# Edge attention: keys and scores as two accumulating products over all 128 output partitions, with zeros beside the weights, in place of two products side by side on 64 output partitions each

## The chip, the core and the metric

One core of a Trainium2 chip runs the whole program once. The metric is the device time of that execution in microseconds (us). The engines named below are TensorE (PE in the rows, PEld for its weight loads), VectorE (DVE), ScalarE (ACT), GpSimd (POOL) and SyncE (SP, which here only starts transfers).

## The reference, cut to what matters

The program is two layers of a graph network over 6250 nodes and 206250 edges: a five-hop propagation with a linear layer and a layer norm, and then an attention over the edges, with its output product and another layer norm. The change touches the attention alone. For each edge with source node `src` and destination `dst`:

```
x_src = x1[src]                                      # 128 values
k = ((x_src * (sh @ Wang_k.T)) @ Wlin_k) * (relu(ea @ W1k + b1k) @ W2k)   # 64 = 8 heads of 8
v = ((x_src * (sh @ Wang_v.T)) @ Wlin_v) * (relu(ea @ W1v + b1v) @ W2v)   # 128 = 8 heads of 16
alpha[h] = sum over the 8 columns of head h of  q'[dst] * k               # q' = q times Wdot
attn = softmax of alpha over the edges of one dst;  out[dst] = sum of attn * v
```

Everything in it is float32.

## The kernel before, in words

Edges lie sorted by destination. A tile is 128 edges, a group 4 tiles (512 edges). `edge_attention` walks over pairs of groups: iteration i takes group i and group N + i (N = 202), so there are 202 iterations and 8 tiles in each. Where the program says `g`, it is the group of the pair, 0 or 1.

Each engine runs its own list, in the order written out by hand, and waits on semaphores. Within iteration i:

- **POOL** gathers the 128-value rows of 8 tiles of source nodes from the table of nodes, one indirect transfer a tile, into one of three buffers `x_rows` (L2213). The gathers of a later iteration start when TensorE has turned the rows that stood in that buffer (`p_xt`).
- **PE** in this order: every fourth iteration `turn_weights` (L2269); `values` (L2300, 8 products of 128x128 by 128, for the iteration 7 earlier); `turn_x` (L2323, 8 transposes of gathered rows, for the next iteration); `radial_values` (L2310); `hidden` (L2332); `keys_and_radial` (L2290 and L2292); `scores` of the iteration before (L2279); `turn_q` (L2342); `gates` for keys (L2350); `spread_out` (L2253, 8 products); `gates` for values (L2350 again).
- **ACT** copies the turned rows to `x_t` (L2410), makes the two hidden layers (L2416, L2419), and copies the finished sums to `out_rows` (L2387) when `spread_out` is done (`p_seg`). `turn_x` and `turn_weights` write the same PSUM tile `turn_ps` and so wait for that copy (`a_out`).
- **DVE** multiplies gates with rows, `x_gk` (L2450, after `p_gk`) and `x_gv` (L2454, after `p_gv`), then the value side (L2460 to L2479), the running queries (L2491), `rkq` and `prod` of `keys` (L2501, L2506), and every fourth iteration `find_most` (L2514 to L2524), three passes over the scores.
- **SP** stores `out_rows` and loads what iteration i + 2 needs.

`ring_ps` are two PSUM tiles used in turn; the product that takes a tile waits until its last reader is done. So `values` waits for `x_gk` of the same iteration (`v_gk`).

Keys: the two groups of the pair stand on output partitions 0 to 63 and 64 to 127. `wlin_k` is 128x64, and two products with it, one for each group, write the two partition halves of a PSUM bank. Scores: `head_sum` is 128x64 for each of the 4 iterations of a batch, with ones that add the 8 columns of a head; two products, for two halves of the edges (`u`), write the two partition halves of `score_ps` and accumulate over 4 iterations.

Of the kernel before, what the change touches and what calls it, by code (L numbers as in the profile page):

```python
# [15 lines left out]
ALU = mybir.AluOpType  # L16
# [3 lines left out]
P = 128  # L20
D = 128
DQ = 64
H = 8
# [68 lines left out]
def program(nc, a, out):  # L92
# [33 lines left out]
    with ExitStack() as whole:  # L126
# [26 lines left out]
        with nc.sbuf_tensor("feats_hops", [P, NB, D], F32) as feats:  # L153
            propagate(nc, sem, a, T_bytes, crowded, 0, parts, q_first, ident, dinv_s, x_res, feats, by_block, NB, G)
            propagate_full(nc, sem, a, as_matrix(T_full), crowded, 1, in_order["feats"], ident, dinv, x_res, feats, by_block, NB, halves)
            first_layer(nc, a, sem, spent, NB, ident, x_res, feats, dinv_s, x1_table, q_first, q_place, q_table, G)
        edge_attention(nc, a, sem, spent, parts, x1_table, src_s, q_first, same_row, neg_table, keep_table, sums_table, ident,
                       fpos, G)
        last_layer(nc, a, sem, spent, sums_table, next_table, x1_table, ident, row_first, row_next, has_edges, x_res, out, NB, N, G)
# [1827 lines left out]
def edge_attention(nc, a, whole_sem, spent, parts, x1_table, src_ix, q_first, same_row, neg_table, keep_table, sums_table, ident,  # L1987
                   fpos, G):

    N = G // 2  # L1990
    BATCH = 4
# [7 lines left out]
    with ExitStack() as ctx:  # L1999
        def sb(name, shape, dt=F32):  # L2000
            return ctx.enter_context(nc.sbuf_tensor(f"e_{name}", shape, dt))

        def pair(name, shape, dt=F32):
            return [sb(f"{name}{s}", shape, dt) for s in range(2)]

        def sem(name):
            held = ctx.enter_context(nc.semaphore(f"e_{name}"))
            spent.append(held.num)
            return held
# [6 lines left out]
        w_lo = sb("w_lo", [4 * EA, 4 * D], FR)  # L2016
        stack = sb("stack", [P, 2 * D], FR)
        gate_w = sb("gate_w", [P, 4, D], FR)
        wlin_k = sb("wlin_k", [D, DQ])
        wlin_v = sb("wlin_v", [D, D])  # L2020
        b1 = [sb(f"b1_{n}", [2 * HID, 1]) for n in range(2)]
        w2k = sb("w2k", [2 * HID, 2 * DQ])
        w2v = sb("w2v", [2 * HID, D])
        ones = sb("ones", [P, 2 * H])
        by_head = sb("by_head", [P, 2 * H])
        head_sum = sb("head_sum", [P, BATCH, 8 * H])
        iota_i = sb("iota_i", [P, P], I32)
        iota = sb("iota", [P, P])

# [7 lines left out]
        x_gk = pair("x_gk", [P, 2, GE])  # L2037
# [22 lines left out]
        score_ps = ctx.enter_context(nc.psum_tensor("e_score_ps", [P, 2 * P], F32))  # L2060

        w_in = sem("w_in")
# [4 lines left out]
        const = sem("const")  # L2067
        keys_clear = sem("keys_clear")
# [15 lines left out]
        v_top, v_most, v_drop, v_lsum = sem("v_top"), sem("v_most"), sem("v_drop"), sem("v_lsum")  # L2084
        block = ctx.enter_context(nc.Block())

        n_w = 16 * 13

        def group(i, g):
            return g * N + i  # L2090
# [14 lines left out]
        def _(sp):  # L2105
# [5 lines left out]
            for n in range(2):  # L2111
                for g in range(2):
                    at = 2 * D + n * D + g * HID
                    sp.dma_start(w_all_f[g * 2 * EA:(g + 1) * 2 * EA, at:at + HID],
                                 a["W1"][:, n * HID:(n + 1) * HID].unsqueeze(0).to_broadcast([2, EA, HID])
                                 ).then_inc(w_in, 16)
            for dst, name in ((wlin_k, "Wlin_k"), (wlin_v, "Wlin_v")):
                sp.dma_start(dst[:], a[name]).then_inc(w_in, 16)
            sp.wait_ge(keys_clear, 1)
            for g in range(2):  # L2120
                sp.dma_start(w2k[g * HID:(g + 1) * HID, g * DQ:(g + 1) * DQ], a["W2k"]).then_inc(w_in, 16)
            sp.dma_start(w2v[:], a["W2v"].unsqueeze(0).to_broadcast([2, HID, D])).then_inc(w_in, 16)
            for n in range(2):
# [63 lines left out]
        @block.gpsimd  # L2187
        def _(pool):
            nc.gpsimd.memset(w_all_f[:], 0.0).then_inc(w_clear, 1)
            nc.gpsimd.memset(w2k[:], 0.0).then_inc(keys_clear, 1)  # L2190
            nc.gpsimd.memset(gate_w[:].bitcast(F32), 0.0).then_inc(gates_clear, 1)
            nc.gpsimd.iota(iota_i[:], [[1, P]], base=0, channel_multiplier=0).then_inc(const, 1)
            nc.gpsimd.memset(ones[:], 1.0).then_inc(heads, 1)
            nc.gpsimd.memset(head_sum[:], 0.0).then_inc(heads, 1)
            nc.gpsimd.memset(q_t[1][:, GE - 1:GE], 0.0).then_inc(const, 1)
            for s in range(2):
                nc.gpsimd.memset(neg[s][:, 2 * P:2 * P + 1], -BIG).then_inc(const, 1)
                nc.gpsimd.memset(keep[s][:, 2 * P:2 * P + 1], 0.0).then_inc(const, 1)
            pool.wait_ge(heads, 2)
            nc.gpsimd.affine_select(out=by_head[:], in_=ones[:], compare_op=ALU.is_ge, fill=0.0, base=0,  # L2200
                                    pattern=[[-(DQ // H), 2 * H]], channel_multiplier=1).then_inc(heads, 1)
            pool.wait_ge(heads, 3)
            for p in range(BATCH):
                nc.gpsimd.affine_select(out=head_sum[:, p, p * 2 * H:(p + 1) * 2 * H], in_=by_head[:],
                                        compare_op=ALU.is_ge, fill=0.0, base=DQ // H - 1,
                                        pattern=[[DQ // H, 2 * H]], channel_multiplier=-1).then_inc(const, 1)
            for i in range(N):
                if i >= XR:
                    pool.wait_ge(p_xt, i - XR + 1)
                for g in range(2):  # L2210
                    for t in range(GT):
                        at = group(i, g) * GT + t
                        nc.gpsimd.indirect_dma_start(  # L2213
                            x_rows[i % XR][:, g * GT + t, :], None, x1_table,
                            bass.IndirectOffsetOnAxis(ap=src_ix[:, at:at + 1], axis=0)).then_inc(x_got[i % XR], 16)

        @block.tensor
        def _(pe):
            pe.wait_ge(w_in, n_w)
            pe.wait_ge(stacked, 96)  # L2220
            pe.wait_ge(const, 10)

            def exists(m):
                i, n = divmod(m, 5)
# [2 lines left out]
            def ring_bank(m):  # L2227
                before = m - 2
                while before >= 0 and not exists(before):
                    before -= 2  # L2230
                if before >= 0:
                    i, n = divmod(before, 5)
                    if n == 0:
                        pe.wait_ge(v_gk, i + 1)
                    elif n == 1:
                        pe.wait_ge(v_gv, i + 1)
                    elif n == 2:
                        pe.wait_ge(v_lw, i - LAG + 1)
                    elif n == 3:
                        pe.wait_ge(v_weighted, i - LAG + 1)  # L2240
                    else:
                        pe.wait_ge(v_prod, i + 1)
                return ring_ps[m % 2]
# [28 lines left out]
            def scores(i):  # L2272
                n, p = divmod(i, BATCH)
                pe.wait_ge(v_prod, i + 1)
                if p == 0 and n >= 1:
                    pe.wait_ge(v_drop, n)
                by_half = prod[i % 2][:].rearrange("r (v u e) -> r u v e", v=2, u=2)
                for u in range(2):
                    mm = nc.tensor.matmul(  # L2279
                        score_ps[u * 64:(u + 1) * 64, :].rearrange("r (v e) -> r v e", v=2),  # L2280
                        head_sum[:, p, :], by_half[:, u, :, :], start=(p == 0),
                        stop=(p == BATCH - 1 or i == N - 1), skip_group_check=True)
                mm.then_inc(p_score, 1)

            def keys_and_radial(i):
                s = i % 2
                pe.wait_ge(v_gk, i + 1)
                pe.wait_ge(a_hid, i + 1)
                bank = ring_bank(5 * i + 4)
                nc.tensor.matmul(bank[:, 1, :], w2k[:], hid_k[s][:], start=True, stop=True).then_inc(p_rk, 1)  # L2290
                for g in range(2):
                    mm = nc.tensor.matmul(bank[g * 64:(g + 1) * 64, 0, :], wlin_k[:], x_gk[s][:, g, :],  # L2292
                                          start=True, stop=True)
                mm.then_inc(p_lk, 1)

            def values(i, j):
# [56 lines left out]
            for i in ITERATIONS:  # L2353
                j = i - LAG
                if chain_at(i - 2) is not None:
                    turn_weights(chain_at(i - 2), i)
                if on(j):
                    values(i, j)
                if on(i + 1):
                    turn_x(i + 1, i)  # L2360
                if on(j):
                    radial_values(i, j)
                if on(i + 1):
                    hidden(i + 1)
                if on(i):
                    keys_and_radial(i)
                if on(i - 1):
                    scores(i - 1)
                if on(i + 1):
                    turn_q(i + 1)  # L2370
                    gates(i + 1, 0, p_gk)
                if on(j):
                    spread_out(j, i)
                if on(i + 1):
                    gates(i + 1, 1, p_gv)
# [62 lines left out]
        def _(dve):  # L2438
            dve.wait_ge(w_cut, 1)
            nc.vector.tensor_tensor(w_lo[:], w_all_f[:], w_hi[:].bitcast(F32), ALU.subtract).then_inc(w_cut, 1)  # L2440
            dve.wait_ge(const, 10)
            nc.vector.tensor_copy(iota[:], iota_i[:]).then_inc(const, 1)
            dve.wait_ge(const, 11)

            def gate(i):
                dve.wait_ge(p_gk, i + 1)
# [538 lines left out]
```

## Time and profile before

| | |
|---|---|
| median of 3 runs | 5530.73 us (5526.93 to 5550.81) |
| profiled execution, its own time | 5520.3 us |
| its span, first to last instruction | 5518.6 us |
| edge attention in it (first gather to the last products of its tail) | about 2001 to 5300 us |
| share of the span in which an engine is busy | PE 76%, PEld 63%, DVE 54%, ACT 35%, POOL 34% |

A row of TensorE gives when a product was started and how long it is taken to last; its end is modelled. Rows of the other engines are measured. What an engine's row shows as idle time before it is the time since its last work; behind the arrow stands what ended the wait, "remote" where no recorded instruction's end fits.

### The profile page before, as it was taken

How to read it: one execution, taken by the hardware profiler on the slowest of the kernel's cores; microseconds unless marked ns; L12 is line 12 of the kernel's file. 1: busy time of each engine (PE TensorE's matmuls, PEld its weight loads, DVE VectorE, ACT ScalarE, POOL GpSimd, SP SyncE). 2: the span in 40 equal slices, each digit the busy share in tenths (PEclk: the TensorE clock that was granted, in tenths of full speed). 3: DMA queues.
4: the chain of work that ended last, by engine and by line, in shares of the span. 5: the costliest groups of instructions: out<-in, count | busy, mean ns of one | idle time of the engine just before them, and what ended most of it. 6: DMA issues, size and time to landing. Idle time of an engine off the chain costs nothing. (4 is left out here: it accounts for less than half of the span.)

```text
span 5518.6 us, 72663 instructions
## 1 busy us (share of the span) xinstructions
PE 4206.1 (76%) x26543; PEld 3483.4 (63%) x26543; DVE 3007.6 (54%) x3964; ACT 1934.3 (35%) x2480; POOL 1894.7 (34%) x2002
## 2 busy tenths in 40 slices
PE   4658999999999747777777777777777777777742
PEld 3657999999999634555555555555555555555632
DVE  7985444444443425555555555555555555555644
ACT  5655666656555312222222222222222222222213
POOL 4540000000000065544444444444444444444343
PEclk8778999999999858989889888889888888888875
DMA  6988999999995234544445454544445544545434
GB/s 164 203 189 272 296 294 293 294 290 296 293 278 181 91 95 135 148 139 138 140 134 146 132 145 133 144 140 137 138 137 139 141 142 134 144 136 141 134 112 48
DMA packets 1014254, 950.00 MB, mean 172 GB/s; under 512 B 705662, under 2 KB 811914, under 8 KB 1013764
## 3 DMA queue, kind: packets, MB, share of 16 engines
q1 hardware_dynamic: 951955, 814.30, 50.4%
q0 software_dynamic: 61936, 130.95, 10.2%
q8 instruction: 219, 3.59, 0.3%
q14 instruction: 144, 1.17, 0.1%
HBM read 655.09 MB, written 289.56 MB: 171 GB/s over the span
## 5 line engine op out<-in xcount | busy, mean ns | idle before, releaser
L2213 POOL DMA_INDIRECT e_x_rows<-x_table,src_s x1616 | 1533.5, 949 | 1667.7 <-PE e_turn_ps L2323 1214.4
L1204 PE MATMUL acc<-t_wide,scaled 128*128 128x448 f32 x6860 | 1413.3, 367 | 24.3 <-DVE t_wide L1297 24.3
L1204 PEld LDWEIGHTS acc<-t_wide,scaled 128*128 128x128 f32 x6860 | 1285.1, 188 | 132.9 <-DVE scaled L1315 24.7
L1239 ACT CAST t_wide<-t_ring 128x1568 fp32r<-128x1568 uint8 x490 | 737.4, 1505 | 569.5 <-PE acc L1204 539.6
L1297 DVE CAST t_wide<-t_ring 128x1568 fp32r<-128x1568 uint8 x490 | 478.4, 977 | 745.0 <-PE acc L1204 716.8
L2300 PE MATMUL e_ring_ps<-e_wlin_v,e_x_gv 128*128 128x128 f32 x3232 | 554.9, 343 | 347.1 <-DVE e_x_gk L2450 229.5
L2300 PEld LDWEIGHTS e_ring_ps<-e_wlin_v,e_x_gv 128*128 128x128 f32 x3232 | 522.2, 253 | 405.1 <-DVE e_x_gk L2450 257.8
L2387 ACT COPY e_out_rows<-e_turn_ps 128x1024 f32<-128x1024 f32 x202 | 204.4, 1012 | 1370.1 <-remote 1311.5
L2450 DVE TENSOR_TENSOR e_x_gk<-e_ring_ps,e_x_t 128x1024 f32<-128x1024 f32 x202 | 247.2, 1224 | 553.9 <-remote 468.5
L1671 POOL MEMSET l_wdot<- 64x64 f32 x1 | 0.1, 144 | 1457.3 <-POOLq L1403 1457.3
L2454 DVE TENSOR_TENSOR e_x_gv<-e_ring_ps,e_x_t 128x1024 f32<-128x1024 f32 x202 | 246.7, 1221 | 418.6 <-remote 407.8
L2323 PE MATMUL e_turn_ps<-ident,e_x_rows 128*128 128x128 f32 x1616 | 275.3, 327 | 222.6 <-ACT e_out_rows L2387 176.3
L2253 PEld LDWEIGHTS e_turn_ps<-e_weighted,e_spot 128*128 128x128 f32 x3232 | 391.2, 192 | 30.0 <-DVE e_weighted L2479 12.2
L2410 ACT COPY e_x_t<-e_turn_ps 128x1024 f32<-128x1024 f32 x202 | 204.4, 1012 | 570.4 <-PE e_turn_ps L2323 500.4
L2253 PE MATMUL e_turn_ps<-e_weighted,e_spot 128*128 128x128 f32 x3232 | 393.9, 275 | 10.2 <-DVE e_weighted L2479 10.2
L2323 PEld LDWEIGHTS e_turn_ps<-ident,e_x_rows 128*128 128x128 f32 x1616 | 239.7, 175 | 238.5 <-issue 237.6
L2470 DVE TENSOR_TENSOR e_lw<-e_ring_ps,e_w_t 128x1024 f32<-128x1024 f32 x202 | 246.6, 1221 | 217.6 <-PE e_ring_ps L2300 215.9
L596 PE MATMUL lists_rows_ps<-lists_hot_lo,lists_hot_hi 128*128 128x100 fp8e4 x3200 | 223.0, 240 | 115.7 <-POOL lists_hot_hi L408 88.1
L596 PEld LDWEIGHTS lists_rows_ps<-lists_hot_lo,lists_hot_hi 128*128 128x128 fp8e4 x3200 | 206.9, 113 | 133.4 <-issue 70.2
L2350 PE MATMUL e_ring_ps<-e_sh,e_gate_w 128*128 128x512 f32 x808 | 288.4, 440 | 1.6 <-issue 1.6
L2310 PE MATMUL e_ring_ps<-e_w2v,e_hid_v 64*128 64x128 f32 x3232 | 267.8, 312 | 1.0 <-issue 0.5
L2479 DVE TENSOR_TENSOR e_weighted<-e_ring_ps,e_lw 128x1024 f32<-128x1024 f32 x202 | 244.4, 1210 | 34.1 <-PE e_ring_ps L2310 24.8
(266 smaller groups left out, 4930.7 us busy)
## 6 DMA issues: line engine op xcount, KB each, us to landing
t_ring<-adjacency_bytes SPq DMA_DIRECT2D x490, 512.0 KB, 5.8
sums_table<-e_out_rows SPq DMA_DIRECT2D x202, 576.0 KB
q_first<-hop_zeros_q SPq DMA_DIRECT2D x101, 512.0 KB, 5.8
e_sh<-parts_sh SPq DMA_DIRECT2D x404, 128.0 KB
e_ea<-parts_ea SPq DMA_DIRECT2D x404, 128.0 KB
e_q_rows<-q_first SPq DMA_DIRECT2D x404, 128.0 KB
e_same<-same_row SPq DMA_DIRECT2D x404, 128.0 KB
adjacency_bytes<-lists_staged SPq DMA_DIRECT2D x196, 256.0 KB
```

The lines of the kernel that those rows point to most:

```text
L596: mm = nc.tensor.matmul(rows_ps[t % 2][:, side, col * LO:(col + 1) * LO], his[:, i * P - i % 2 * SLOTS:i * P - i % 2 * SLOTS + P], los[:, ...
L1204: mm = nc.tensor.matmul(acc[c][:, 0:n], U[p][:, b, :], wide[m % WIDE_RING][:, lo:lo + n], start=(b == 0 and p == 0), stop=(b == NB - 1 and ...
L1239: nc.scalar.copy(into, of).then_inc(wide_act, 1)
L1297: nc.vector.tensor_copy(into, of).then_inc(wide_dve, 1)
L2213: nc.gpsimd.indirect_dma_start(x_rows[i % XR][:, g * GT + t, :], None, x1_table, bass.IndirectOffsetOnAxis(ap=src_ix[:, at:at + 1], axis=0 ...
L2253: mm = nc.tensor.matmul(turn_ps[:, k // GT, k % GT * P:(k % GT + 1) * P], spot[j % 2][:, k, :], weighted[j % 2][:, k, :], start=True, stop ...
L2300: mm = nc.tensor.matmul(bank[:, k // GT, at], x_gv[:, j % VR, k // GT, at], wlin_v[:], start=True, stop=True)
L2310: mm = nc.tensor.matmul(bank[:, g, at], hid_v[rows, j % VR, at], w2v[rows, :], start=True, stop=True)
L2323: tr = nc.tensor.transpose(turn_ps[:, k // GT, k % GT * P:(k % GT + 1) * P], x_rows[r % XR][:, k, :], ident[:])
L2350: mm = nc.tensor.matmul(bank[:, g, :], gate_w[:, 2 * n + g, :], sh[s][:], start=True, stop=True)
L2450: nc.vector.tensor_tensor(x_gk[i % 2][:], ring_ps[(5 * i) % 2][:], x_t[i % 2][:], ALU.mult).then_inc(v_gk, 1)
L2454: nc.vector.tensor_tensor(x_gv[:, i % VR, :, :], ring_ps[(5 * i + 1) % 2][:], x_t[i % 2][:], ALU.mult).then_inc(v_gv, 1)
```

## The change

`wlin_k` becomes two 128x128 matrices: in matrix g, `Wlin_k` fills the 64 columns from g * 64 and the others are zero. The product for group g now writes all 128 output partitions, and the second adds to the first. `head_sum` becomes two 128x128 matrices for each iteration of a batch, in the same manner, and the two products of `scores` write all 128 partitions and accumulate. The results on the partitions are the same as before. The clearing of `wlin_k` is one more memset on POOL, one load more is on SP's list, and 8 small selects take the place of 4. The counts in the waits follow.

```diff
-        wlin_k = sb("wlin_k", [D, DQ])
+        wlin_k = sb("wlin_k", [D, 2, 2 * DQ])
...
-        head_sum = sb("head_sum", [P, BATCH, 8 * H])
+        head_sum = sb("head_sum", [P, BATCH, 2, 16 * H])
...
-        n_w = 16 * 13
+        n_w = 16 * 14
...
-            for dst, name in ((wlin_k, "Wlin_k"), (wlin_v, "Wlin_v")):
-                sp.dma_start(dst[:], a[name]).then_inc(w_in, 16)
-            sp.wait_ge(keys_clear, 1)
+            sp.dma_start(wlin_v[:], a["Wlin_v"]).then_inc(w_in, 16)
+            sp.wait_ge(keys_clear, 2)
             for g in range(2):
+                sp.dma_start(wlin_k[:, g, g * DQ:(g + 1) * DQ], a["Wlin_k"]).then_inc(w_in, 16)
...
             nc.gpsimd.memset(w2k[:], 0.0).then_inc(keys_clear, 1)
+            nc.gpsimd.memset(wlin_k[:], 0.0).then_inc(keys_clear, 1)
...
             for p in range(BATCH):
-                nc.gpsimd.affine_select(out=head_sum[:, p, p * 2 * H:(p + 1) * 2 * H], in_=by_head[:],
-                                        compare_op=ALU.is_ge, fill=0.0, base=DQ // H - 1,
-                                        pattern=[[DQ // H, 2 * H]], channel_multiplier=-1).then_inc(const, 1)
+                for u in range(2):
+                    at = u * 8 * H + p * 2 * H
+                    nc.gpsimd.affine_select(out=head_sum[:, p, u, at:at + 2 * H], in_=by_head[:],
+                                            compare_op=ALU.is_ge, fill=0.0, base=DQ // H - 1,
+                                            pattern=[[DQ // H, 2 * H]], channel_multiplier=-1).then_inc(const, 1)
...
                 for u in range(2):
                     mm = nc.tensor.matmul(
-                        score_ps[u * 64:(u + 1) * 64, :].rearrange("r (v e) -> r v e", v=2),
-                        head_sum[:, p, :], by_half[:, u, :, :], start=(p == 0),
-                        stop=(p == BATCH - 1 or i == N - 1), skip_group_check=True)
+                        score_ps[:, 0:2 * P].rearrange("r (v e) -> r v e", v=2),
+                        head_sum[:, p, u, :], by_half[:, u, :, :], start=(p == 0 and u == 0),
+                        stop=(u == 1 and (p == BATCH - 1 or i == N - 1)), skip_group_check=True)
...
                 for g in range(2):
-                    mm = nc.tensor.matmul(bank[g * 64:(g + 1) * 64, 0, :], wlin_k[:], x_gk[s][:, g, :],
-                                          start=True, stop=True)
+                    mm = nc.tensor.matmul(bank[:, 0, :], wlin_k[:, g, :], x_gk[s][:, g, :],
+                                          start=(g == 0), stop=(g == 1))
```

## Rows read from the trace of the kernel before

**Rows 1.** Busy us of PE, PEld, DVE, ACT, POOL by stretch; granted clock, DMA share, GB/s.

```profile
2200.00:5150.00 2950.00, 2200.64 (x14200) 1687.43 (x14200) 1653.96 (x1653) 700.83 (x1101) 1390.35 (x1467) 0.88 0.49 139
5206.00:5240.00 34.00, 33.69 (x246) 26.39 (x245) 26.47 (x28) 11.80 (x19) 0.00 (x0) 0.96 0.39 123
```

**Rows 2.** Waits by engine and line in 2200 to 5150: total us, times, longest.

```profile
ACT e_out_rows L2387 <- remote: 1260.7, 180, 9.1
...
DVE e_x_gk L2450 <- remote: 428.8, 131, 6.5
```

**Rows 3.** Line L2410 in 2200 to 5150: count, durations (ns), first and last start.

```profile
L2410 ACT COPY e_x_t<-e_turn_ps x183: 1012/1012/1014, 2212.6 to 5145.3; 128x1024 f32<-128x1024 f32 x183
```

**Rows 4.** Timeline of one iteration after the last gather: start, length (us), what.

```profile
5220.85 1.01 ACT L2410 COPY e_x_t<-e_turn_ps 128x1024 f32<-128x1024 f32 x1 [1.92 <-PE e_turn_ps L2323]
...
5222.55 1.02 PE L2290 MATMUL e_ring_ps<-e_hid_k,e_w2k 128*128 128x512 f32 x2
...
5223.50 1.08 PE L2292 MATMUL e_ring_ps<-e_x_gk,e_wlin_k 128*64 128x512 f32 x4
...
5224.41 0.60 PE L2279 MATMUL e_score_ps<-e_prod,e_head_sum 128*64 128x256 f32 x4
...
5224.94 0.66 PE L2342 MATMUL e_q_ps<-ident,e_q_rows 128*128 128x128 f32 x4
...
5227.61 0.72 PE L2350 MATMUL e_ring_ps<-e_sh,e_gate_w 128*128 128x512 f32 x2
...
5227.89 1.01 ACT L2387 COPY e_out_rows<-e_turn_ps 128x1024 f32<-128x1024 f32 x1 [3.88 <-PE e_turn_ps L2253]
...
5231.02 1.01 ACT L2410 COPY e_x_t<-e_turn_ps 128x1024 f32<-128x1024 f32 x1 [1.92 <-PE e_turn_ps L2323]
```

**Rows 5.** Timeline of two iterations of the steady attention, the lines named.

```profile
3355.03 1.01 ACT L2410 COPY e_x_t<-e_turn_ps 128x1024 f32<-128x1024 f32 x1 [1.93 <-PE e_turn_ps L2323]
...
3363.49 0.72 PE L2350 MATMUL e_ring_ps<-e_sh,e_gate_w 128*128 128x512 f32 x2
...
3365.17 2.05 PE L2300 MATMUL e_ring_ps<-e_wlin_v,e_x_gv 128*128 128x128 f32 x16 [0.96 <-issue]
...
3366.82 1.01 ACT L2387 COPY e_out_rows<-e_turn_ps 128x1024 f32<-128x1024 f32 x1 [7.37 <-remote]
...
3369.08 1.01 ACT L2410 COPY e_x_t<-e_turn_ps 128x1024 f32<-128x1024 f32 x1 [1.05 <-PE e_turn_ps L2323]
...
3375.83 0.72 PE L2350 MATMUL e_ring_ps<-e_sh,e_gate_w 128*128 128x512 f32 x2
...
3378.05 1.11 POOL L2213 DMA_INDIRECT e_x_rows<-x_table,src_s  x1 [0.30 <-issue]
...
3381.29 1.22 DVE L2450 TENSOR_TENSOR e_x_gk<-e_ring_ps,e_x_t 128x1024 f32<-128x1024 f32 x1 [2.42 <-remote]
...
3381.45 1.01 ACT L2387 COPY e_out_rows<-e_turn_ps 128x1024 f32<-128x1024 f32 x1 [2.13 <-remote]
...
3382.57 3.77 PE L2300 MATMUL e_ring_ps<-e_wlin_v,e_x_gv 128*128 128x128 f32 x16 [6.02 <-DVE e_x_gk L2450]
...
3387.25 1.01 ACT L2410 COPY e_x_t<-e_turn_ps 128x1024 f32<-128x1024 f32 x1 [4.60 <-PE e_turn_ps L2323]
```

**Rows 6.** Timeline of the attention's start, before its first product on 64 output partitions.

```profile
2024.38 2.06 PE L2350 MATMUL e_ring_ps<-e_sh,e_gate_w 128*128 128x512 f32 x4
...
2038.54 1.23 DVE L2450 TENSOR_TENSOR e_x_gk<-e_ring_ps,e_x_t 128x1024 f32<-128x1024 f32 x1 [26.61 <-remote]
...
2040.39 0.94 POOL L2213 DMA_INDIRECT e_x_rows<-x_table,src_s  x1 [0.30 <-issue]
```

**Rows 7.** Timeline of POOL's preparations ahead of the first gather.

```profile
1999.86 0.30 POOL L2194 MEMSET e_head_sum<- 128x256 f32 x1
...
2000.64 0.63 POOL L2204 TENSOR_SCALAR_AFFINE_SELECT e_head_sum<-e_by_head 128x16 f32<-128x16 f32 x4
```

**Rows 8.** Busy us of PE and PEld at line L2300 alone, steady attention; clock, DMA.

```profile
2200.00:5150.00 2950.00, 511.61 (x2928) 480.96 (x2928) 0.88 0.49 139
```

More of the change, by code:

```diff
@@ L2220, in _ @@
             pe.wait_ge(stacked, 96)
-            pe.wait_ge(const, 10)
+            pe.wait_ge(const, 14)
             def exists(m):
@@ L2440, in _ @@
             nc.vector.tensor_tensor(w_lo[:], w_all_f[:], w_hi[:].bitcast(F32), ALU.subtract).then_inc(w_cut, 1)
-            dve.wait_ge(const, 10)
+            dve.wait_ge(const, 14)
             nc.vector.tensor_copy(iota[:], iota_i[:]).then_inc(const, 1)
-            dve.wait_ge(const, 11)
+            dve.wait_ge(const, 15)
             def gate(i):
```

## The prediction

> **What bounds the kernel now.** I read the busy time by stretch first, then the waits, then one line's count, and last the timeline of single iterations. The attention is some 3300 of 5520 us, and only it holds the changed products. In its steady part TensorE is busy 2200.64 of 2950 us, and no other engine is near that; after the last gather it is busy 33.69 of 34 us [rows 1]. So there are two regimes, and the reader should see that they are bound by different things.
>
> The `x_t` copy marks the end of `turn_x`, once an iteration. After the last gather two of them stand 10.17 us apart (5220.85 to 5231.02), `out_rows` starts 0.28 us after the start of the gates' product before it, and TensorE never idles [rows 4]: TensorE is the bound. In the steady part 183 copies lie between 2212.6 and 5145.3, so 16.11 us an iteration [rows 3]. The extra 6 us are waits in which no recorded work ends: `out_rows` waits 1260.7 us in 180 cases and `x_gk` 428.8 us for "remote" [rows 2]. The two iterations in the timeline show where. Counted from the `x_t` copy, in the second one the last gates' product ends at 3375.83 + 0.72 = 3376.55, that is at 7.47 us. The `out_rows` copy, which needs only `spread_out` ahead of that product, starts at 12.37 us [rows 5]. POOL's last gather of the burst starts at 8.97 us. TensorE's rows are finished, but its consumers are released 4 to 5 us later, once the burst of 8 gathers is over. I take this as a hold: signals of TensorE reach their waiters late while gathers run. Three things speak for it. After the last gather the hold is gone with the same products in place [rows 4]. At the very start, ahead of any product on 64 partitions, both gates' products have ended by 2026.44, and `x_gk` starts only at 2038.54, amid a long run of gathers whose last starts at 2040.39 [rows 6]. And the release is tied to the burst, not to TensorE's work: in the first iteration of that timeline the gates end late, at 3364.21 = 9.18 us, and `out_rows` starts at 11.79 us, earlier than in the second.
>
> What follows the release closes the loop: the copy (1.01 us), then `turn_x` or `turn_weights`, and `values` after `x_gk`. Where `x_gk` was released early, `values` runs under the hold (3365.17) and the next copy comes after 14.05 us; where late, `values` starts at 3382.57, takes 3.77 instead of 2.05 us at the lower clock, and the iteration takes 18.17 us [rows 5]. Of 182 iterations between the first and last copy of [rows 3], 80 take under 15 us and 72 over 17.
>
> **The change part by part.** *Keys.* From the start of the one full 128x128 product (L2290, 512 columns) to the keys is 0.95 us; from the keys to the scores 0.91 us for two products on 64 partitions each [rows 4]. The two run beside each other; on all 128 partitions each costs what L2290 costs: 2 x 0.95 - 0.91 = +0.99 us, or, if one alone takes what the pair takes, +0.91. *Scores.* 0.53 us from their start to `turn_q` for two of 256 columns side by side [rows 4]; one after the other +0.53, or +0.45, half of 0.91 for half the columns. Together +1.52 at most, and +1.36 less the two changes of form that go (0.08 each, from 0.53 - 0.45) = +1.2 at least. I take 1.25 us an iteration at the full clock, near the low end because the 0.95 holds such a change of form; 1.4 at the mean 0.88 [rows 1]. The wider weight loads are in the 0.95 of L2290, whose weights have 128 columns.
>
> The Trainium skill (TensorE: Matmul & The Clock Gate, "Packing small matmuls") says that products on different column tiles run concurrently; the row agrees, 0.91 us for two against 0.95 for one, and by that rule this change gives TensorE's packing away. The skill's page TensorEngine Tiling (Array Packing), "Key Properties", says that a change of tiling mode drains the array, which speaks for the change: two such changes go. The rows agree with a small drain, 0.08 us each; without that rule the work added would be 1.4 us in place of 1.25.
>
> *What of it lies on the path.* The added work stands after `turn_x` and before the last gates. In a steady iteration it moves their end from 7.5 to 8.75 us, still 3 us ahead of the release near 11.8. The trace has made this experiment already. Of the 182 iterations, 135 have their last gates' product end 7.46 to 7.60 us after the copy (mean 7.48), start `out_rows` at 11.70 and last 16.04 us. In 25 it ends at 8.2 to 9.4 (mean 8.81, slow clock ahead of it), `out_rows` starts at 11.92 and the iteration lasts 16.17. So 1.33 us more on TensorE there cost 0.13 us of the iteration. For 1.25 us that is 0.12; over 198 iterations (202 less the 4 behind the last gather) +24 us. Bounds: nothing, and 0.22 (the shift of `out_rows`), +44 us. The cover is the hold; if it were gone, the whole 1.25 us would show.
>
> *Where no gather runs* TensorE is the bound: 4 iterations with keys and 5 with scores after 5206, about +5 us.
>
> *Who is queued behind.* `prod` waits for the keys and comes 0.9 us later, and after it on DVE `find_most` and `x_gk`. `x_gk` also needs the gates, later by 1.25 us; it matters only where it was released in the middle of the burst, which is in the 0.12.
>
> *Clock.* TensorE idles 4 us an iteration, the mean clock is 0.88 in the steady part and 0.96 where it never idles [rows 1]. 1.25 us less idle time should give a little back: the clock's distance to 1 shrinks in proportion, 0.12 x 1.25 / 4 = 0.04 at most, of which only `values` (2.05 us at the full clock) lies on the path in half of the iterations: 0.04 x 2.05 x 198 / 2 = 8 us at most in proportion; I take -8.
>
> *Setup.* Before the first gather POOL gets a memset like that of `head_sum` (0.30), twice the memset (+0.30), and 4 more selects (0.63) [rows 7]: +1.2 us. SP's one more load stands ahead of loads that the first gathers cover, so nothing; with no cover I bound its issue by POOL's costliest, 1.11 us [rows 5]. PSUM, DVE, ACT and stores do what they did: nothing, as the sizes they read are the same.
>
> **Sum.** 24 + 5 - 8 + 1 = +22 us. Against the profiled execution, 5520.3, that is 5542; the median of the runs shown is 10 us above it, and on that 5530.7 + 22 = 5553 us.
>
> **The rivals.**
> *TensorE's work adds up (12%).* The hold could be a rate at which TensorE's signals or reads go through during gathers, and then more work ends later by its length. For it: TensorE is the busiest engine, and the second iteration of [rows 5] has both the hold and a wait for `x_gk`. Against it: the 25 late iterations. Price: 1.25 to 1.4 us x 202 = +253 to +283, 5784 to 5814 us; 5657 if half of it were absorbed.
> *`x_gk` slips one release further (12%).* If signals get through only between one gather and the next (an estimate: an eighth of 11.8 us, 1.5 us apart), all iterations with an early `x_gk` could move one point on. Those under 14.5 us would hardly change, those in the middle by 1.1 to 1.7: 0.4 us a mean iteration, +80 us, 5600 to 5640.
> *The clock pays (12%), the other side.* The mechanism is the fall of the clock in the idle time ahead of `values`: 3.77 against 2.05 us [rows 5]. All `values` together take 511.61 us in 183 iterations [rows 8], 2.80 each; if the shorter idle time kept half of the falls away, that is 0.37 x 202 = 75 us, and with the +30 of the rest 5486. It decides (28 us under the median) from four tenths of the falls gone. The Trainium skill's page TensorE: Matmul & The Clock Gate ("Why this matters for your kernels") says that idle gaps between bursts bring the lower clock back; the rows agree, 0.96 without gaps.
> *The products on 64 partitions make the hold worse (8%).* The long waits marked remote in [rows 5] all stand behind the keys. If full-width products let `x_gk` out early, most iterations would come to 14 to 15 us, 1 us less on average: 5530.7 - 198 = 5333. The start of the attention [rows 6] speaks against it. A change that doesn't do what it says (products still side by side) isn't possible, as both write the same partitions.
>
> **How the numbers follow.** Likeliest, 56%: hidden under the hold, 5553 us, its own range 5515 to 5600. What a measurement here can tell from no change is 0.5%, 28 us. Of the 56%, 2 go to faster, 36 to same, 18 to slower (over 5558). With the rivals: slower 18 + 12 + 12 = 42%, faster 2 + 12 + 8 = 22%, same 36%. The range leaves out the last rival (8%) and most of the first: 5450 to 5720.
>
> **What would show it.** In the profile after: L2292 and L2279 on 128*128, 1.8 us from the keys' start to the scores' and 0.9 from there to `turn_q`; the end of an iteration's last gates 8.7 us after the `x_t` copy; `out_rows` still 11.7 to 12 after it; iterations after the last gather 11.4 us in place of 10.17; PE busy 0.08 higher as a share of the steady part; the clock at 0.88 to 0.90. Wrong it is if `out_rows` moves along with the gates, or if the share of iterations under 15 us (80 of 182) changes much.

## The result and the profile after

The changed kernel takes 5548.42 us (median of 42 runs), the kernel before 5530.21 in 42 runs beside it: ratio of the medians 1.003, 95% interval 1.0022 to 1.0039. It is slower by 18 us, less than the 28 us that was set as the bound of "no change", and 5 us under the forecast of 5553.

The first fence is the busy time of the changed kernel in the steady attention (busy us of PE, PEld, DVE, ACT, POOL, then granted clock, DMA share, GB/s), to be held against [rows 1]; below it, in the same form with PE and PEld alone, is the line of `values`, against [rows 8].

```profile
2200.00:5150.00 2950.00, 2340.42 (x14206) 1864.91 (x14205) 1652.72 (x1651) 701.29 (x1100) 1389.38 (x1466) 0.90 0.49 140
```

```profile
2200.00:5150.00 2950.00, 497.97 (x2928) 471.82 (x2928) 0.90 0.49 140
```

TensorE works 140 us more in the same stretch, for the same number of iterations, and its mean clock is 0.90 in place of 0.88: it has the lower clock for 569 us of the stretch, where the kernel before has it for 713. The next rows are the `x_t` copies of that stretch (line, count, durations in ns, first and last start), then the waits.

```profile
L2413 ACT COPY e_x_t<-e_turn_ps x184: 1012/1012/1013, 2200.7 to 5148.4; 128x1024 f32<-128x1024 f32 x184
```

```profile
ACT e_out_rows L2390 <- remote: 1256.9, 178, 9.1
...
DVE e_x_gk L2453 <- remote: 351.9, 97, 6.5
```

(5148.4 - 2200.7) / 183 = 16.11 us an iteration, as in [rows 3]. The wait of `out_rows` is the same 7 us in nearly every iteration [rows 2]. The 1 us of added work went into it without moving its end. The wait of `x_gk` for "remote" is shorter, 351.9 in place of 428.8 us; of these 77 us, 54 seem to change only their name, as the waits of `x_gk` put down to the gates grow from 49.5 to 103.3 us. Over all iterations `x_gk` starts 8.82 us after the copy in place of 8.71: the gates come 1 us later, their release hardly. One iteration of the timeline shows it:

```profile
3361.51 1.01 ACT L2413 COPY e_x_t<-e_turn_ps 128x1024 f32<-128x1024 f32 x1 [1.92 <-PE e_turn_ps L2326]
...
3363.61 1.02 PE L2293 MATMUL e_ring_ps<-e_hid_k,e_w2k 128*128 128x512 f32 x2
...
3364.47 1.88 PE L2295 MATMUL e_ring_ps<-e_x_gk,e_wlin_k 128*128 128x512 f32 x4
...
3366.18 1.03 PE L2282 MATMUL e_score_ps<-e_prod,e_head_sum 128*128 128x256 f32 x4
...
3369.66 0.72 PE L2353 MATMUL e_ring_ps<-e_sh,e_gate_w 128*128 128x512 f32 x2
...
3371.08 1.22 DVE L2453 TENSOR_TENSOR e_x_gk<-e_ring_ps,e_x_t 128x1024 f32<-128x1024 f32 x1 [3.59 <-remote]
...
3373.30 1.01 ACT L2390 COPY e_out_rows<-e_turn_ps 128x1024 f32<-128x1024 f32 x1 [8.13 <-remote]
```

Keys to scores is 1.71 us in place of 0.91, the last gates end 3370.38 - 3361.51 = 8.87 us after the copy (median over the stretch 8.46, before 7.48), and `out_rows` starts at 11.79 us, exactly where it did in the first iteration of [rows 5] (mean over the stretch 11.78, before 11.73).

What moved is at the two ends. The rows give the first and last start of all gathers, and of POOL's preparations: the first one, which the change does not touch, and those that are new or grew, against [rows 7]:

```profile
L2216 POOL DMA_INDIRECT e_x_rows<-x_table,src_s x1616: 938/944/1399, 2003.5 to 5204.8; - x180
```

```profile
1999.18 0.52 POOL L2189 MEMSET e_w_all_f<- 64x512 f32 x1 [4.90 <-POOLq L1587]
...
1999.78 0.31 POOL L2191 MEMSET e_wlin_k<- 128x256 f32 x1
...
2000.74 0.94 POOL L2195 MEMSET e_head_sum<- 128x1024 f32 x1
...
2002.16 1.21 POOL L2207 TENSOR_SCALAR_AFFINE_SELECT e_head_sum<-e_by_head 128x16 f32<-128x16 f32 x8
```

In the kernel before the first one stands here:

```profile
1998.55 0.52 POOL L2189 MEMSET e_w_all_f<- 64x512 f32 x1 [4.92 <-POOLq L1587]
```

After the last gather, against [rows 4]:

```profile
5214.02 1.01 ACT L2413 COPY e_x_t<-e_turn_ps 128x1024 f32<-128x1024 f32 x1 [3.03 <-PE e_turn_ps L2326]
5225.16 1.01 ACT L2413 COPY e_x_t<-e_turn_ps 128x1024 f32<-128x1024 f32 x1 [1.91 <-PE e_turn_ps L2326]
5236.31 1.01 ACT L2413 COPY e_x_t<-e_turn_ps 128x1024 f32<-128x1024 f32 x1 [1.91 <-PE e_turn_ps L2326]
```

The first gather starts 2.1 us later (2001.4 before); 0.6 us of that was there before the preparations began, and 1.5 is theirs. And the gathers take 3201.3 us in all, 1.2 more. Behind the last one an iteration takes 11.14 us in place of 10.17, and the stage's last `out_rows` starts 98.7 us after it in place of 94.8: +3.9. The sum is 7 us, and the profiled executions are 5527.1 and 5520.3 us. The medians of 42 runs are 18 us apart: the profiled execution of the kernel before lies 10 us under its median, that of the changed kernel 21 us. The other 11 us, 0.06 us an iteration, are thus in no profile and stay unattributed.

### The profile page after: what moved, and what is told of

Its sections match the earlier page's. It is cut to its first block and busy times, and to the rows that moved or that the text cites. A ratio compares the mean times of both kernels' runs of the same rounds, so it can differ in the third digit from the quotient of the medians.

```text
span 5525.3 us, 72669 instructions
## 1 busy us (share of the span) xinstructions
PE 4368.5 (79%) x26543; PEld 3688.5 (67%) x26543; DVE 3007.9 (54%) x3964; ACT 1936.4 (35%) x2480; POOL 1894.6 (34%) x2007
## 5 line engine op out<-in xcount | busy, mean ns | idle before, releaser
L2303 PE MATMUL e_ring_ps<-e_wlin_v,e_x_gv 128*128 128x128 f32 x3232 | 541.5, 337 | 250.2 <-DVE e_x_gk L2453 190.7
L2295 PE MATMUL e_ring_ps<-e_x_gk,e_wlin_k 128*128 128x512 f32 x808 | 384.7, 599 | 0.0
L2295 PEld LDWEIGHTS e_ring_ps<-e_x_gk,e_wlin_k 128*128 128x128 f32 x808 | 157.2, 195 | 202.5 <-issue 202.5
```

Source lines behind the costliest of these rows:

```text
L2295: mm = nc.tensor.matmul(bank[:, 0, :], wlin_k[:, g, :], x_gk[s][:, g, :], start=(g == 0), stop=(g == 1))
L2303: mm = nc.tensor.matmul(bank[:, k // GT, at], x_gv[:, j % VR, k // GT, at], wlin_v[:], start=True, stop=True)
```

## The experiments

The runs below were made on three chips, numbered 3, 8 and 15, on which the kernel before took 5607 to 5629 us in place of 5530. So a figure of one of them is best held against a run on the same chip. Every ratio is against runs of the kernel before on the same chip. The kernel before, sent as a run of its own, gives the size of nothing:

> The kernel before, unchanged, as a run of its own: what the comparison gives for no change at all, and its profile on this chip (on the two chips of the earlier runs it took 5610 and 5629 us, where the first took 5530). Ratio 0.998 to 1.002. Its steady iterations should be longer than 16.11 us by the difference: 16.5.

Measured: 5598.52 against 5606.99 us, ratio 0.999 (0.9972 to 1.0009), steady iterations of 16.55 us.

### Is the cover the gathers' hold?

Both kernels with the gathers of the first three iterations alone; all later iterations turn the same rows again, so the output is another.

```diff
-            for i in range(N):
-                if i >= XR:
-                    pool.wait_ge(p_xt, i - XR + 1)
+            for i in range(XR):
...
-                pe.wait_ge(x_got[r % XR], 16 * K * (r // XR + 1))
+                pe.wait_ge(x_got[r % XR], 16 * K)
```

> The kernel before with the gathers of the first three iterations alone; all later iterations turn the same rows again (the gathered rows are left out, so the output is another). Hold by gathers: every iteration is like those after the last gather, 10.2 us (find_most every fourth may add a little), out_rows 0.3 us after the start of the last gates: 5530 - 5.9 x 198 = about 4360 us. If the hold is TensorE's own (its forms on 64 partitions), or comes from stores and loads of SP: iterations stay at 14 to 16 us, 5100 to 5530.

> The changed kernel with the gathers of the first three iterations alone, as in the run before it. Hold: with the cover gone, TensorE is the bound and the change shows in full: 0.97 us an iteration more than the kernel before without gathers, +195 us (4.5% of some 4360). If the change is cheap for another reason than the cover (the products side by side took as long as those one after the other): no more than 20 us apart.

Measured: 4439.48 us (4436.58 to 4440.91) and 4635.24 us (4633.9 to 4638.9). The kernel before was expected at about 4360 us; it takes 80 us more, since only the iterations without `turn_weights` come down to 10.27 us, and every fourth takes 11.86. Without gathers the change costs 195.8 us, 0.97 us in each of 202 iterations, which is what the uncovered iterations of the profile had shown. The `x_t` copies of the two, first the kernel before, in the stretch 2200 to 4200:

```profile
L2408 ACT COPY e_x_t<-e_turn_ps x183: 1012/1013/1014, 2209.2 to 4149.2; 128x1024 f32<-128x1024 f32 x183
```

```profile
L2411 ACT COPY e_x_t<-e_turn_ps x172: 1012/1012/1013, 2203.9 to 4193.0; 128x1024 f32<-128x1024 f32 x172
```

10.66 and 11.63 us an iteration. The wait of `out_rows` is no longer "remote" but ends with TensorE's product (571.1 us, <-PE e_turn_ps L2251). So the cover is shown: same change, 196 us without gathers, 18 with them.

Traffic or indirection? A plain transfer in each gather's place:

```diff
-                        nc.gpsimd.indirect_dma_start(
-                            x_rows[i % XR][:, g * GT + t, :], None, x1_table,
-                            bass.IndirectOffsetOnAxis(ap=src_ix[:, at:at + 1], axis=0)).then_inc(x_got[i % XR], 16)
+                        b = at % (x1_table.shape[0] // P)
+                        nc.gpsimd.dma_start(x_rows[i % XR][:, g * GT + t, :],
+                                            x1_table[b * P:(b + 1) * P, :]).then_inc(x_got[i % XR], 16)
```

> The kernel before with each gather replaced by a plain transfer that POOL issues at the same place: 128 consecutive rows of 512 bytes of the same table into the same buffer (so rows that are no sources of the tile are used; the output is another). Bytes, sizes of rows, waits and counts are the same. If the hold comes from indirect gathers (their descriptors made by POOL): no hold, out_rows 0.3 us after the start of the last gates, iterations 10.2 to 11 us, about 4450 us. If it comes from that much more traffic into the buffers: the hold stays, 5300 to 5600 us.

Measured: 4429.73 us, ratio 0.787. One iteration of it:

```profile
3010.29 1.01 ACT L2410 COPY e_x_t<-e_turn_ps 128x1024 f32<-128x1024 f32 x1 [1.74 <-PE e_turn_ps L2323]
3010.55 4.29 POOL L2214 DMA_DIRECT2D e_x_rows<-x_table  x8 [7.63 <-PE e_turn_ps L2323]
...
3017.05 0.72 PE L2350 MATMUL e_ring_ps<-e_sh,e_gate_w 128*128 128x512 f32 x2
3017.33 1.01 ACT L2387 COPY e_out_rows<-e_turn_ps 128x1024 f32<-128x1024 f32 x1 [3.87 <-PE e_turn_ps L2253]
```

The same bytes by the same engine's queue, in as many packets (32 a transfer), and no hold: `out_rows` starts 0.28 us after the last gates' start. So neither the bytes nor their number of packets make the hold; it comes with the indirect transfers. The edit changes three things at once: the form of the transfer, the addresses (128 consecutive rows in place of scattered ones), and the time that POOL takes for 8 of them (4.29 us in place of 9.9). No run tells these apart; indirect transfers of consecutive rows would. Nor is it shown whether TensorE's products are done late in the hold or only their signals arrive late.

### The two parts alone

> The changed keys with the scores of the kernel before (two products on 64 partitions). The keys' two products one after the other add some 0.8 us to an iteration. Hold: +2 us at the setup, +3 us in the 4 iterations behind the last gather, and 0 to 0.1 us in each other: +5 to +20 us, ratio 1.001 to 1.004, not to be told from the whole change. Work adds up: +160 us, 1.029.

> The changed scores with the keys of the kernel before (two products on 64 partitions side by side): +0.3 to +0.4 us of TensorE work an iteration, ahead of the gates. Hold: +1 us at the setup, +2 us behind the last gather, 0 to 0.05 us in each other iteration: 0 to +12 us, ratio 1.000 to 1.002. Work adds up: +70 us, 1.013.

Each run is the changed kernel with the other part of the diff undone. Measured: keys alone 5623.93 against 5629.09, ratio 0.9991 (0.9976 to 1.0006); scores alone 5610.20 against 5606.99, ratio 1.0013 (0.9994 to 1.0032). Neither differs from no change. For the keys alone the interval, -14 to +3 us, lies under the +5 to +20 that were expected. The size of the parts is seen behind the last gather, where nothing covers them, in the last two `x_t` copies of each:

```profile
5328.06 1.01 ACT L2411 COPY e_x_t<-e_turn_ps 128x1024 f32<-128x1024 f32 x1 [1.92 <-PE e_turn_ps L2324]
5339.09 1.01 ACT L2411 COPY e_x_t<-e_turn_ps 128x1024 f32<-128x1024 f32 x1 [1.92 <-PE e_turn_ps L2324]
```

```profile
5307.78 1.01 ACT L2412 COPY e_x_t<-e_turn_ps 128x1024 f32<-128x1024 f32 x1 [1.91 <-PE e_turn_ps L2325]
5318.41 1.01 ACT L2412 COPY e_x_t<-e_turn_ps 128x1024 f32<-128x1024 f32 x1 [1.91 <-PE e_turn_ps L2325]
```

11.03 us with the keys alone, 10.63 with the scores alone, 10.17 with neither, 11.14 with both. The parts cost 0.86 and 0.46, together 1.32, but both at once only 0.97. The missing 0.35 us are put down to the two changes between products on 64 and on 128 partitions, one on the way there and one on the way back, which go only when both parts are made. This takes the rest of the cost to add up, which no run shows by itself. The steady rows agree, and say that the two are not alike: from the start of the product ahead of the keys to the keys is 0.95 us where they are on 64 partitions and 0.86 where they are on 128 (`before` and `after`, medians), so the way there costs 0.09 us, and by this sum the way back the other 0.26.

### How far does the cover reach?

The changed kernel with its pair of key products made twice over, and three times over. What one pair writes the next overwrites, so the output is the same.

```diff
-                for g in range(2):
+                for g in (0, 1) * 2:        # (0, 1) * 3 in the second
                     mm = nc.tensor.matmul(bank[:, 0, :], wlin_k[:, g, :], x_gk[s][:, g, :],
                                           start=(g == 0), stop=(g == 1))
```

> The changed kernel with the pair of key products made twice over (the first pair is overwritten by the second; the output is that of the reference). It adds some 1.7 us of TensorE work to an iteration, between turn_x and the gates, on top of the 1.0 that the change added; the last gates' product should end near 10.2 us after the x_t copy. Hold (signals of TensorE are released near 11.8 us after that copy by the end of the gathers): out_rows stays at 11.7 to 12.2 us, the iteration grows by 0.2 to 0.5 us (later x_gk), the kernel by +40 to +110 us over the changed one: 5590 to 5660. Work adds up: +1.7 x 202 = +340 us, 5890.

> The changed kernel with the pair of key products made three times over: +3.4 us of TensorE work an iteration, last gates' product at 11.9 us after the x_t copy. Hold: TensorE now ends at the release, so the cover is just used up: out_rows at 12 to 12.5, x_gk late in nearly all iterations, so most take the long form (18 us): +1.5 to +2.2 us an iteration, +300 to +450 us. Work adds up: +3.4 x 202 = +690 us. If the step from one to two more pairs costs less than 1.0 us an iteration, the cover reaches further than I think.

Measured: 5682.07 us (ratio 1.0129, 1.0096 to 1.0161), and 5593.57 (0.9974, 0.9959 to 0.9988), against 5610.20. The last gates end at 10.17 and 11.89 us after the copy, as expected. The first run is 72 us over the kernel before; less the 18 us that the change itself costs, that is an estimated 54 over the changed kernel, as the hold has it (40 to 110). The second is a clear miss of both theories: 3.4 us of useless work more in every iteration, and the kernel is no slower than the one before (0.3% faster; the kernel before against itself gave an interval down to 0.9972). The rows of the second in the steady stretch, whole and `values` alone:

```profile
2200.00:5150.00 2950.00, 2711.97 (x15502) 1910.43 (x15501) 1621.87 (x1631) 690.26 (x1086) 1370.63 (x1450) 0.99 0.47 138
```

```profile
2200.00:5150.00 2950.00, 374.81 (x2899) 346.37 (x2900) 0.99 0.47 138
```

TensorE is busy 2712 of 2950 us and its clock is 0.99. `values` takes 374.81 / (2899 / 16) = 2.07 us in place of 2.80 [rows 8]. `x_gk` is late, as foretold (`values` starts 13.3 us after the copy, 11.1 before), but what follows the release runs at the full clock. The iterations with `turn_weights` take 16.91 us, where the kernel before has 17.97 (18.29 in `e11_before_again`); the others gain nothing (16.08, before 15.49 and 15.98). In the first run, with less work added, the clock is 0.92 and `values` still takes 2.78 us. The clock lever, which the prediction gave 8 us in the likeliest case, is the large one.

### Filler that delays nobody

If that is so, the filler belongs behind the last product that anyone waits for early. Of all signals, that of the last gates is needed latest, so their pair of products is made several times over into the same place:

```diff
-                for g in range(2):
+                for g in (0, 1) * (1 + 9 * n):     # 4, 6, 9; 7 on the changed kernel; n = 1: the last gates
                     mm = nc.tensor.matmul(bank[:, g, :], gate_w[:, 2 * n + g, :], sh[s][:], start=True, stop=True)
```

> The kernel before with the last gates' pair of products (L2350, n = 1) made five times over into the same place, 4 pairs or some 2.8 us more a iteration (the same values are written again; the output is that of the reference). TensorE's end moves from 7.5 to 10.3 us after the x_t copy, but x_gk and out_rows depend on earlier products and are not delayed. Hold with the clock as a second lever: the idle stretch ahead of values shrinks to 1 to 2 us, the clock stays at 2.4 GHz, values takes 2.05 in place of 2.80 us; iterations with an early x_gk stay at 14.1 to 14.6 us: 0.5 to 0.9 us less an iteration, -100 to -180 us against the kernel before. Work adds up: +2.8 x 202 = +560. Hold without any clock effect: 0 to +40 us.

> As the run before it, with 6 pairs more, some 4.2 us: TensorE ends at 11.7 us after the x_t copy, at the release itself. Clock lever: all falls of the clock gone, but iterations with an early x_gk now start values at 11.7 at the earliest and last 14.6 to 15; mean 15.3 to 15.7, -80 to -160 us against the kernel before. Hold without any clock effect: +0 to +60. Work adds up: +850.

> The kernel before with 9 more pairs of the last gates' products. The runs with 4 and 6 pairs showed 0.47 us a pair, not 0.7, so TensorE ended at 9.3 and 10.3 us after the x_t copy and part of the idle stretch stayed: 454 and 232 us at half clock between 2200 and 5150 us, where the kernel before has 713. With 9 pairs it ends at 11.7 us, the release itself. Clock lever: under 60 us at half clock, values at 2.05 to 2.2 us, iteration mean 15.3 to 15.7 us: 2.5% to 5% faster than the kernel before, and no slower than with 6 pairs. If 6 pairs were the best point (filler behind the release starts to delay values): 1% to 2.5% faster only.

> The changed kernel with 7 more pairs of the last gates' products: TensorE ends at 11.7 us too, 1.0 us of it the change's and 3.3 filler. Hold: the change costs only what delays x_gk, 0 to 0.15 us an iteration, and +6 us at both ends: 0 to +35 us over the kernel before with 9 pairs. If in the change's own result a gain of the clock hid a loss by later x_gk, that gain is gone here, and the difference is larger: +60 to +120 us (0.3 to 0.6 us an iteration).

| run | chip | added by hand | last gates end, median us | clock in 2200 to 5150 | `values`, us | iteration, us | ratio (95%) |
|---|---|---|---|---|---|---|---|
| e11_before_again | 3 | nothing | 7.47 | 0.87 | 2.91 | 16.55 | 0.999 (0.9972 to 1.0009) |
| e6_fill4 | 15 | 4 pairs | 9.34 | 0.92 | 2.85 | 16.41 | 0.9914 (0.9895 to 0.9934) |
| e7_fill6 | 15 | 6 pairs | 10.28 | 0.96 | 2.51 | 15.90 | 0.9753 (0.9724 to 0.9783) |
| e9_fill9 | 3 | 9 pairs | 11.68 | 1.00 | 1.98 | 15.49 | 0.9675 (0.9643 to 0.9706) |
| e10_fill7_after | 3 | 7 pairs and the change | 11.72 | 1.00 | 1.97 | 15.18 | 0.9588 (0.9561 to 0.9615) |

A pair took 0.47 us, not the 0.7 of its row in [rows 4], whose end is modelled. 4 pairs gave less than expected (50 us off, where 100 to 180 stood), 6 and 9 pairs what was expected. The order is that of the clock and of the time of `values`. That the clock is the cause is argued from this: no run changed the clock without adding products. The best, the changed kernel with 7 pairs, takes 5368.10 us where the kernel before takes 5606.99, 4% less. Its `values`:

```profile
2200.00:5150.00 2950.00, 390.78 (x3168) 378.81 (x3168) 1.00 0.51 146
```

Against both expectations it is also 60 us faster than the kernel before with 9 pairs (5428.21), at the same clock. `x_gk` starts 8.3 us after the copy on average, with 9 pairs on the kernel before 8.8, though its gates end 1.0 us later. One difference shows in the timeline of `e9_fill9`:

```profile
3035.97 4.22 PE L2350 MATMUL e_ring_ps<-e_sh,e_gate_w 128*128 128x512 f32 x17
...
3039.01 1.22 DVE L2450 TENSOR_TENSOR e_x_gk<-e_ring_ps,e_x_t 128x1024 f32<-128x1024 f32 x1 [3.30 <-remote]
3041.11 0.86 PE L2350 MATMUL e_ring_ps<-e_sh,e_gate_w 128*128 128x512 f32 x3 [0.92 <-issue]
3041.24 1.01 ACT L2387 COPY e_out_rows<-e_turn_ps 128x1024 f32<-128x1024 f32 x1 [5.08 <-remote]
```

TensorE stops in the middle of the filler, after 17 of 20 products, until about the release. The last 3 products then stand in the way of `values`. The stops of the steady stretch (total us, times, longest), for `e7_fill6`, `e9_fill9` and `e10_fill7_after`:

```profile
PE e_ring_ps L2350 <- issue: 60.3, 92, 1.8
```

```profile
PE e_ring_ps L2350 <- issue: 73.9, 162, 1.1
```

```profile
PE e_ring_ps L2353 <- issue: 4.1, 9, 1.1
```

The number of filler products alone does not explain them: with 6 pairs on the kernel before, 14 products at this line, there are 92 stops in 186 iterations; with 7 pairs on the changed kernel, 16 products, there are 9 in 190. What is left of what differs is the form of keys and scores, and that the filler starts 1 us later in the iteration. These two were not varied one by one, so the cause of the 60 us stays open.

## Why the prediction was right

*The bound and the hold.* Right, and now shown: 16.11 us an iteration before and after, `out_rows` released at the same 11.8 us, 196 us of cost once the gathers are gone, 18 with them.

*The cost of the steady part.* The experiment that the prediction read in the trace (late gates cost 0.13 us for 1.33) gave +24 us; with the 8 us of the clock that is +16, and measured are at most 12 of the 18 us. How near it came was partly luck. Single iterations scatter by 1.9 us, so the difference between 25 of them and 135 has a standard error of 0.4 us, three times what was read, and by itself could barely tell 0.12 from 1.0. The firmer reading was the shift of `out_rows`, 0.22 us with a standard error of 0.06, which the prediction used as its upper bound (+44 us).

*The size of the added work.* 1.25 us forecast, 0.97 measured. The term that was off is the change of form: taken as 0.08 us each from 0.53 - 0.45, the two come to 0.35 (0.86 + 0.46 - 0.97). The rest of it was near: 1.32 us without what the forms give back, where 1.36 stood.

*Behind the last gather.* +5 forecast, 3.9 measured. *Setup.* +1.2 forecast, 1.5 measured (2.1 with the 0.6 that stood ahead of it): `head_sum` grows fourfold, to 0.94 us, not twofold, as a dimension of 2 comes in and the last one doubles.

*The clock.* -8 us taken for the change. `values` fell from 2.80 to 2.72 us (497.97 / 183), which over half of the iterations is just that; no run shows the term in the time. As a lever the clock was undersized: the prediction took a gain in proportion to the work, and the rival priced half of the falls at 75 us, so all of them at 150. With nearly all of them gone the filler took off 180 us (5428 against 5607), on the changed kernel 239.

*The rivals.* Work adds up: excluded, above all by the second dose and the fillers. `x_gk` one release further: not seen, 82 of 183 iterations under 15 us after, 80 of 182 before. The clock pays: the fillers bear the mechanism out, but the change's 1 us of work took `values` only from 2.80 to 2.72 us; at 3 us of filler in the right place it decides (2.51, and 2.5% off the time). Products on 64 partitions make the hold worse: nothing of it in the parts alone, where each run still has one part on 64 partitions; what is left of it is the open 60 us.

## What to carry to other kernels

Ask of added work on the busiest engine who waits for it and what else that waiter waits for: here the engine was busy three quarters of the time, and 1 us more in each iteration was nearly free (18 us in 202 iterations) because its signals were held until the gathers ended. Price such an edit by the iterations of the trace that already had that delay, with the scatter of the iterations beside the difference, and test the cover by taking away what makes it. And when an engine with a variable clock idles in a wait of fixed end, filler behind its last urgent product can gain more than the added work costs: here 3 to 4% against 0.3%.

## What the runs showed of the hardware

- While POOL issues indirect gathers, waiters for TensorE start long after the rows' ends: in the steady stretch of the kernel before `out_rows` 4.7 us (median) after the end of `spread_out`, `x_gk` up to 7.0 us after its gates, at the start of the attention 12.1 us [rows 6]. With 9 pairs of filler TensorE itself stops after 8 to 19 of the 20 products at that line. With the same bytes by plain transfers (8 in 4.29 us of POOL, in place of 9.9) `out_rows` starts 0.04 us after the end of `spread_out`, and the kernel takes 4430 us where it took 5629. In such a stretch the rows of TensorE say when its products were started and little about when others can use them.
- Products on 64 output partitions run side by side: a pair of 512 columns takes 0.91 us, one full product 0.95 [rows 4], the pair of full ones 1.71. Going from full products to that form and back costs 0.35 us, worked out from the two parts alone against both. The Trainium skill (TensorEngine Tiling (Array Packing), "Key Properties") says that a change of tiling mode drains TensorE; the 0.95 us ahead of keys on 64 partitions, against 0.86 ahead of full ones, agree with that.
- The granted clock rose from 0.87 to 0.92, 0.96 and 1.00 as the idle stretch of some 4 us an iteration was filled with 4, 6 and 9 pairs of products of 0.47 us. `values` followed unevenly, 2.91, 2.85, 2.51 and 1.98 us: the first 4 pairs brought the least.
